# Four linked edits to a fused graph-aggregation and attention kernel: where p is built, how lookups are picked, and two schedules

### What does this kernel compute?

```python
# ctx: (2, 1024, 1024); x: (2, 512, 1024); w = fside, (2, 512, 512), for both weights; blocks 1 to 3 use w[1]
idx = top_k(-squared_distances(ctx), 8)          # per batch, 1024 points
for i in range(4):                               # four blocks, batch of 2
    shortcut = points
    p = where(points >= 0, points, 0.01 * points)
    g = take_along_axis(p, idx)                  # 8 neighbours of each point
    points = (w[min(i, 1)] @ p + sum_k(w[min(i, 1)] @ g)) / 9 + shortcut
# second part: 30 nearest points, spherical coordinates of (x, y, z) differences
idx = top_k(pd, 30)
rel = pts[idx] - pts                             # the "lookups"
feat = [rho, theta, phi, and each minus their mean]
h = three times lrelu(batch_norm(h @ W.T))       # 6 -> 6 -> 3 -> 1, the "network"
att = softmax(h[..., 0])                         # over the 30 neighbours
out = x + sum_k(att * x[idx])
```

### What does the change do?

p is no longer built in separate buffers of 32-bit halves but in the memory of its own high and low parts: `p_first` and `p_second` are names for the memory of `pts_h` and `pts_l`; only the first four tiles still start elsewhere. The waits that kept the old buffers apart are gone. The lookups' picks take a whole tile of 30 neighbours from two banks at once, three instructions where there were six. The list of network steps has 47 slots in place of 51, T0 follows it directly, and the spreads are dealt out differently at the end: those of slots 115 to 119 go before the aggregation, the rest are divided by chunk. The order of ScalarE's work ahead of the iterations, and two slot tables, are changed as well.

```diff
...
+        with nc.sbuf_tensor("p_first", [P, KT, N], F32) as p_first:
+            pass
...
-        with nc.sbuf_tensor("q_all", [P, KT, N], F32) as q_all:
+        with nc.sbuf_tensor("p_second", [P, KT, N], F32) as p_second:
...
-        scratch = sb("scratch", [P, 11 * U + 2 * HALF], F32)
+        scratch = sb("scratch", [P, 6 * N], F32)
...
-        oh_r = scratch[:, 1440:1500].bitcast(BF16).rearrange("p (k r) -> p k r", k=KH)
+        oh_r = scratch[:, 6000:6120].bitcast(BF16).rearrange("p (k r) -> p k r", k=K1)
...
-        pick = scratch[:, 2012:2372].rearrange("p (k j r) -> p k j r", k=KH, j=3)
+        pick = scratch[:, 5280:6000].rearrange("p (k j r) -> p k j r", k=K1, j=3)
...
-        N2 = 2 * CT * 5
...
-        def p32(n):
-            if n < 2 * CT:
-                return x_flat[:, 4 * N + n % CT * HALF:4 * N + (n % CT + 1) * HALF]
-            return scratch[:, 11 * U + (n % 2) * HALF:11 * U + (n % 2 + 1) * HALF]
...
-        def q32(n):
-            if n < 2 * CT:
-                return x_flat[:, 7 * N + n % 2 * HALF:7 * N + (n % 2 + 1) * HALF]
-            if n < N2:
-                return q_all[:, n % NT, 0:HALF]
-            return more[:, 3, (n % 2) * HALF:(n % 2 + 1) * HALF]
+        AHEAD = 4
...
+        def parts(n):
+            m = n % NT
+            if n < AHEAD:
+                a = x_flat[:, 4 * N + n * HALF:4 * N + (n + 1) * HALF]
+                return a, x_flat[:, 7 * N + n % 2 * HALF:7 * N + (n % 2 + 1) * HALF], a
+            return p_first[:, m, 0:HALF], p_second[:, m, 0:HALF], p_second[:, m, 0:HALF]
...
-        ADJ_AT = {3: (8, 9), 6: (10, 11), 8: (12, 13), 12: (14, 15)}
+        ADJ_AT = {3: (8, 9), 6: (10, 11), 9: (12, 13), 14: (14, 15)}
...
-        ROWS_AT = {32: 0, 35: 1, 38: 2, 44: 3}
+        ROWS_AT = {30: 0, 33: 1, 36: 2, 44: 3}
...
-               ((8, 1),), ((9, 0),), ((9, 1),), ((9, 2),), (10,), (), (11,), (12,), (13,), (14,), (15,), (16,), ((21, 0),),
-               (17,), (18,), ((21, 1),), (19, 20), (22,), (24,), (25,), (26,), (27,), (28,), (29,), (31,), (30,), (32,),
-               (33,), (34,), (35,), (37,), (38,), (39,), (40,), (41, 42), (44,), (45,), (46,), (47,), (48,)]
+               ((8, 1),), ((9, 0),), ((9, 1),), ((9, 2),), (10,), (11,), (12,), (13,), (14,), (15,), (16,), ((21, 0),),
+               (17,), (18,), ((21, 1),), (19, 20), (22,), (24, 25), (26,), (27,), (28,), (29,), (31,), (30,), (32,),
+               (33,), (34,), (35,), (37, 38), (39,), (40,), (41, 42), (44, 45), (46,), (47,), (48,)]
...
-        T0 = max(M0 + len(NET), 16 * ITS - NT - 6)
+        T0 = M0 + len(NET)
...
-            return range(min(S_END + TAIL * i, CHUNKS * NG), min(S_END + TAIL * (i + 1), CHUNKS * NG))
...
+            c, t = i // CH, i % CH
+            if c == 0:
+                n = 2 * NG - S_END
+                return range(S_END + n * t // CH // 2 * 2, S_END + n * (t + 1) // CH // 2 * 2)
+            return range(NG * (c + 1) + TAIL * t, NG * (c + 1) + TAIL * (t + 1)) if c < CHUNKS - 1 else range(0)
...
-                sp.wait_ge(s_p1, 2 * CT)
+                sp.wait_ge(s_p1, AHEAD)
...
-                pool.tensor_tensor(p32(n), p32(n), q32(n), ALU.subtract).then_inc(s_p32, 1)
+                a, b, p = parts(n)
+                pool.tensor_tensor(p, a, b, ALU.subtract).then_inc(s_p32, 1)
...
-                pool.tensor_tensor(p_l[:, m, :], p32(n), p_h[:, m, :].bitcast(F32), ALU.subtract).then_inc(s_p1, 1)
+                pool.tensor_tensor(p_l[:, m, :], parts(n)[2], p_h[:, m, :].bitcast(F32), ALU.subtract).then_inc(s_p1, 1)
...
-                if n == NT:
-                    act.wait_ge(s_sqmm, 2 * NH)
-                if n == N2:
-                    act.wait_ge(s_look, 2 * TILES)
-                if 0 < n < N2 and m == 0:
+                if n and m == 0:
...
-                if n >= 2 * CT:
-                    act.wait_ge(s_p1, n - 1)
-                else:
-                    if n >= 2:
-                        act.wait_ge(s_p32, n - 1)
-                    if n >= CT:
-                        act.wait_ge(s_p1, n - CT + 1)
+                if 2 <= n < AHEAD:
+                    act.wait_ge(s_p32, n - 1)
+                a, b_, _ = parts(n)
...
-                act.activation(p32(n), src, ACT.Relu).then_inc(s_pr, 1)
-                act.activation(q32(n), src, ACT.Relu, scale=-SLOPE0).then_inc(s_pr, 1)
+                act.activation(a, src, ACT.Relu).then_inc(s_pr, 1)
+                act.activation(b_, src, ACT.Relu, scale=-SLOPE0).then_inc(s_pr, 1)
...
-                act.copy(p_h[:, n % NT, :], p32(n)).then_inc(s_p0, 1)
+                act.copy(p_h[:, n % NT, :], parts(n)[2]).then_inc(s_p0, 1)
...
+            act.wait_ge(s_g, NT + 3)
+            p_high(0)
+            p_high(1)
...
+                    if 16 * it + j > S0:
+                        spread_out(2 * (16 * it + j - S0) - 2)
...
-            def pick_r(u):
-                T, k0 = u // 2, (u % 2) * KH
+            def pick_r(T):
...
-                link(dve.tensor_tensor(oh_r, r_all[:, T, k0:k0 + KH].unsqueeze(2).to_broadcast([P, KH, AB]),
-                                       iota_r[:, 0:AB].unsqueeze(1).to_broadcast([P, KH, AB]), ALU.is_equal))
-                dve.wait_ge(s_look, u + 1)
-                dve.tensor_tensor(pick, bank[6 + u % 2][:, 0:3 * KH * AB]
-                                  .rearrange("p (k j r) -> p k j r", k=KH, j=3),
-                                  oh_r.unsqueeze(2).to_broadcast([P, KH, 3, AB]), ALU.mult).then_inc(s_pick, 1)
-                dve.wait_ge(s_pick, u + 1)
-                link(dve.tensor_reduce(near[:, :, T, k0:k0 + KH], pick.rearrange("p k j r -> p j k r"),
-                                       AX_X, ALU.add))
+                link(dve.tensor_tensor(oh_r, r_all[:, T, 0:K1].unsqueeze(2).to_broadcast([P, K1, AB]),
+                                       iota_r[:, 0:AB].unsqueeze(1).to_broadcast([P, K1, AB]), ALU.is_equal))
+                dve.wait_ge(s_look, 2 * T + 2)
+                dve.tensor_tensor(pick.rearrange("p (h k) j r -> p h k j r", h=2),
+                                  two[:, :, 0:3 * KH * AB].rearrange("p h (k j r) -> p h k j r", k=KH, j=3),
+                                  oh_r.rearrange("p (h k) r -> p h k r", h=2).unsqueeze(3)
+                                  .to_broadcast([P, 2, KH, 3, AB]), ALU.mult).then_inc(s_pick, 1)
+                dve.wait_ge(s_pick, T + 1)
+                link(dve.tensor_reduce(near[:, :, T, :], pick.rearrange("p k j r -> p j k r"), AX_X, ALU.add))
...
-                    dve.wait_ge(s_p1, 2 * CT * ITS)
...
-                for u in (2 * (g - G0) - 4, 2 * (g - G0) - 3):
-                    if 0 <= u < 2 * TILES:
-                        pick_r(u)
+                if 0 <= g - G0 - 2 < TILES:
+                    pick_r(g - G0 - 2)
...
-                    pe.wait_ge(s_pick, u - 1)
+                    pe.wait_ge(s_pick, u // 2)
...
+                    if 16 * it + j > S0:
+                        spread(2 * (16 * it + j - S0) - 2)
```

More of the change, by code:

```diff
@@ L848, in _ @@
             gram_out(11)
+            act.wait_ge(s_g, NT + 3)
+            p_high(0)
+            p_high(1)
             adjacency(6)
[L851 to L855, removed]
+            p_high(2)
+            p_high(3)
             mirror_out(11)
@@ L858, in _ @@
             nbr_out(5)
+            p_halves(4)
+            p_halves(5)
+            mirror_out(12)
+            gram_out(13)
+            p_halves(6)
+            p_halves(7)
+            mirror_out(13)
+            gram_out(14)
             p_high(4)
             p_high(5)
[L861 to L864, removed]
+            mirror_out(14)
+            gram_out(15)
             adjacency(7)
-            mirror_out(13)
             p_high(6)
             p_high(7)
-            gram_out(14)
-            mirror_out(14)
-            gram_out(15)
             nbr_out(6)
```

### What does the profiler show before the change?

One profiled execution on the slowest core, in us unless ns is written; L12 is line 12 of the kernel. 1 busy time (PEld: TensorE's weight loads), 2 busy tenths in 40 slices (PEclk: granted clock), 3 DMA queues, 4 the chain that ended last, 5 costly groups with the idle time before them and its releaser, 6 DMA issues.

```text
span 769.8 us, 13026 instructions
## 1 busy us (share of the span) xinstructions
PE 725.2 (94%) x5434; PEld 595.1 (77%) x5434; DVE 589.1 (77%) x876; ACT 294.8 (38%) x497; POOL 253.0 (33%) x216
## 2 busy tenths in 40 slices
PE   6999998998999898999899998998998898999998
PEld 5789887886788686788778886876876686777776
DVE  4799998897699799777986886755653697888741
ACT  7455456365424244100422253463444133333320
POOL 3179638836416246200640262262172000000000
PEclk9999999999999998989999999998998998999999
DMA  9500201100000124355300000000000000010101
GB/s 355 140 2 5 106 1 30 53 28 1 0 1 1 56 75 162 125 176 166 130 2 1 1 0 1 1 0 1 0 1 1 0 2 1 29 43 28 41 30 55
DMA packets 21419, 35.66 MB, mean 46 GB/s; under 512 B 10096, under 2 KB 10096, under 8 KB 21360
## 3 DMA queue, kind: packets, MB, share of 16 engines
q1 hardware_dynamic: 20832, 33.78, 13.1%
q10 hardware_dynamic: 528, 1.05, 0.4%
HBM read 30.50 MB, written 4.33 MB: 45 GB/s over the span
## 4 chain that ended last, share of the span: by engine, by line
PE 61%; POOL 15%; ACT 11%; DVE 9%; issue 3%; DMA 1%; ACTq 0%; SPq 0%; DVEq 0%; POOLq 0%
PE bank L1440 23%; POOL scratch L485 7%; POOL pts_l L490 7%; PE bank L1487 5%; PE bank L1578 4%; PE bank L1545 4%; PE bank L1580 4%; PE bank L1579 4%; ACT scratch L701 3%; PE bank L1351 3%; PE bank L1353 3%; PE bank L1352 3%; PE bank L1462 2%; PE bank L1463 2%; PE bank L1464 2%
## 5 line engine op out<-in xcount | busy, mean ns | idle before, releaser
L1440 PE MATMUL bank<-nbr,pts_h 128*128 128x512 f32 x512 | 208.5, 407 | 12.0 <-POOL pts_l L490 11.9
L1440 PE MATMUL bank<-nbr,pts_l 128*128 128x512 f32 x512 | 205.1, 401 | 0.0
L1440 PEld LDWEIGHTS bank<-nbr,pts_h 128*128 128x128 f32 x512 | 99.8, 195 | 37.9 <-POOL pts_l L490 16.3
L715 ACT CAST pts_h<-bank 128x512 fp32r<-128x512 f32 x64 | 37.2, 587 | 207.2 <-PE bank L1440 207.2
L1440 PEld LDWEIGHTS bank<-nbr,pts_l 128*128 128x128 f32 x512 | 99.8, 195 | 20.7 <-issue 0.2
L1462 PE MATMUL bank<-wT,pts_h 128*128 128x512 f32 x256 | 104.5, 408 | 0.0
L1463 PE MATMUL bank<-wT,pts_h 128*128 128x512 f32 x256 | 102.1, 399 | 0.0
L1464 PE MATMUL bank<-wT,pts_l 128*128 128x512 f32 x256 | 101.7, 397 | 0.0
L970 DVE TENSOR_TENSOR pts_l<-bank,pts_h 128x512 fp32r<-128x512 f32 x64 | 43.9, 687 | 65.2 <-ACT pts_h L715 64.9
L485 POOL TENSOR_TENSOR scratch<-scratch,q_all 128x512 f32<-128x512 f32 x32 | 42.3, 1327 | 112.6 <-ACT q_all L702 112.6
L1351 PE MATMUL bank<-pts_h 128*128 128x512 f32 (+3 forms) x192 | 69.9, 364 | 7.5 <-DVE pts_l L913 7.1
(11 more groups left out here) (201 smaller groups left out, 1338.4 us busy)
## 6 DMA issues: line engine op xcount, KB each, us to landing
more<-a_rows SPq DMA_DIRECT2D x17, 480.0 KB, 4.4
scratch<-a_rows SPq DMA_DIRECT2D x15, 480.0 KB, 4.4
X<-in_ctx SPq DMA_DIRECT2D x12, 512.0 KB, 6.2
out_dram<-X SPq DMA_DIRECT2D x16, 256.0 KB, 2.0
more<-in_ctx SPq DMA_DIRECT2D x4, 512.0 KB, 5.7
X<-in_x SPq DMA_DIRECT2D x2, 1024.0 KB, 5.1
X<-in_x SPq DMA_DIRECT2D x1, 1536.0 KB, 8.2
w_raw<-in_fside_BxSxS SPq DMA_DIRECT2D x1, 1024.0 KB, 11.4
```

The source lines that it names most:

```text
L1440: mm = pe.matmul(bank[u % 3][:], p[:, m, t * P:(t + 1) * P], nbr[b][:, m, hf * HALF:(hf + 1) * HALF], start=(m == 0 and part_ == 0), stop= ...
```

### How long did it take before?

| what | value |
|---|---|
| time, median of 3 | 770.29 us |
| the profiled execution's own time | 771.61 us |
| its span in the profile | 769.8 us |
| TensorE matmul busy | 725.2 us (94%) |
| VectorE busy | 589.1 us (77%) |
| ScalarE busy | 294.8 us (38%) |
| GpSimd busy | 253.0 us (33%) |
| mean granted TensorE clock | 0.965 |
| chain that ended last | PE 61%, POOL 15%, ACT 11%, DVE 9%, issue 3% |

### What did the forecast say?

TensorE was taken to set the time, with its idle time and half clock to be won. The terms 11.9 + 9 + 3 + 3 - 4, about 23 us, off 770.3 gave 747 us, range 736 to 760.

### Faster or slower?

Change in run time: -3.3%.

The kernel after takes 745.11 us (median of 4 runs, 744.61 to 748.21) against 770.97 us for the kernel before beside it; the ratio is 0.9671, 95% interval [0.964, 0.9702].

What follows compares the result with a forecast made beforehand.

Steps and rivals of the forecast that it cites:

- the ring of buffers: Building p: ScalarE's halves wait for the low part two tiles back; GpSimd waits 1.3 of 3.9 us a tile.
- The waits for the low part: TensorE's matmuls wait 11.9 us at seven places for GpSimd's low part of p; these waits should go.
- The half clock behind the stalls: TensorE's granted clock falls behind each wait for a low part; 9 us put on winning this back.
- VectorE takes back 4 us while the selections run: VectorE, busy 82.7 of 90 us during the selections, takes back about 4 us of the early stalls' gain.
- The picks: Lookups on VectorE: a tile's picks go from 3.0 to an estimated 2.4 us; TensorE gets perhaps 3 us.
- The earlier network: Network ends four or five slots earlier, hiding part of the 3.4 us one-hot wait and its clock dip: 3 us.
- The way to a slower time: Lookups wait for whole merged picks, 0.7 us stall and clock dip in 16 tiles: about 776 us; slower, chance 0.04.

### Why was the prediction right?

The forecast was 747 us, range 736 to 760, faster; measured were 745.1 us against 771.0, a gain of 25.9 us. The main cause is the one it named: the ring of buffers in which ScalarE could not start a tile of p before GpSimd had finished the low part two tiles back. Two runs show it from both sides. With p in place alone, and nothing else of the change, the kernel took 746.0 us against 769.6, which is the whole gain within what can be measured. With the whole change and only that one wait put back it took 763.8 us, 18.7 us more than without it: 12.0 us of that is time without a matmul and 6.6 us clock.

That the sum came out within 2 us is partly luck, as errors in its terms cancelled. For p in place the forecast had 11.9 us of waits and 9 us of clock less 4 us taken back by VectorE, 16.9 us; measured were 23.6. For the picks and the network it had 6 us; together they brought 4.9 us. For the orders of work it had nothing; they cost 3.9 us. These differences are taken between kernels timed at different times, beside which the kernel before took 769.6 to 771.0 us.

- **The waits for the low part, 11.9 us.** Right in mechanism: with p in place alone none of them is left, and GpSimd's tile went from 3.9 to 2.6 us. The time without a matmul fell from 769.8 - 725.2 = 44.6 us to 32.9 us, by 11.7, but that match is chance. 3.4 us more went, which TensorE had waited for adjacency diagonals between 160 and 195 us (GpSimd makes them between tiles of p), and some 3.5 us of other waits were added, mostly at the lookups (10.7 us against 8.7). One of the forecast's figures does not show the ring: of the 112.6 us that GpSimd's join idled over 32 tiles, 81 us were three long waits, each before the first tile of an iteration, and 31.6 us the 24 short ones. With the whole change the join idles 207.3 us, and TensorE's matmuls wait 0.1 us at the aggregations.
- **The half clock behind the stalls, put at 9 us.** About right for what it named. Length times missing clock, in the four places of the kernel before where a clock dip follows these waits, is some 10 us. In all, full clock lost, as (1 - mean granted clock) x span, is 26.9 us before, 12.6 us with p in place alone and 10.4 us after: 14 us from p alone, 16 us in all, more than half of what the traces differ by. The difference is not all due to the ring. 1.7 us stood behind the wait for diagonals (clock 0.88 from 183 to 197 us). 5.3 us lie at two places where the waits are the same in both kernels and only the clock differs: 0.91 and 1.00 around a wait of 2.7 us ahead of the iterations, 0.86 and 1.00 at the start of the tail. Against these, some 3 us more are lost elsewhere. And one pair of traces overstates it: the profiled execution before has the lowest clock of its kernel (0.965, others up to 0.971), so its span is 26.6 us longer than that with p in place alone, where the medians differ by 23.6. The two levels, 1.2 and 2.4 GHz, are as the Trainium skill has them (TensorE: Matmul & The Clock Gate, "What's actually happening"). Its section "A second HAM failure mode: psum-queue depth-cycling" tells of another kernel, in which frequent short idles between groups of matmuls let the clock go back and forth between them; this case's trace agrees that short waits can do it, but here single waits of 1.7 to 2.6 us, tens of microseconds apart, were enough.
- **VectorE takes back 4 us while the selections run.** The size was right and the place wrong. With p in place alone, iterations 0 and 1 went from 113.7 to 106.9 us and iteration 2 from 69.1 to 66.0 us, 9.9 us in all, with TensorE busy 106.86 of 106.90 us in the first stretch: a busy share of 92% on VectorE there was no sign that TensorE could not go faster. VectorE took 3.9 us back one iteration later, at the lookups, where iteration 3 grew from 91.5 to 95.4 us and TensorE's idle time in it from 4.8 to 7.1 us.
- **The picks, put at 3 us.** Too small in the changed kernel: with half tiles the time was 752.5 us, 7.4 us more, with an interval clear of the whole change's. A pick by whole tiles takes 0.907 + 0.903 + 0.669 = 2.5 us (an estimated 2.4 had been said), and iteration 3 takes 91.5 us with it and 95.8 us with halves. So the picks give back what VectorE would take once p is in place. The other 3 us come and go with the clock in iteration 7, where no pick runs, and by the 4.9 us for picks and network together the picks alone would be nearer 3 to 5 us. The multiply fits a fixed part of 2 x 532 - 907 = 157 ns and about 1.04 ns per element. The Trainium skill (GPSIMD Engine Reference, "3.1 Elementwise — side-by-side cycle accounting") gives about 156 ns for a VectorE instruction's dispatch and about one cycle per element, at 0.96 GHz, and this case's multiply agrees.
- **The earlier network, put at 3 us.** With the old slots the kernel took 746.8 us, 1.7 us more, and 3.0 us more from the projections of iteration 6 to the end. The sign is as forecast, but the intervals overlap, so a gain in the time is not shown.
- **The orders: a term that was missing.** The prediction gave ScalarE's new order ahead of the iterations no time. It costs 3.6 us: with the old order put back into the changed kernel the time was 741.5 us. High parts of tiles 4 and 5 come behind two rows of the gram, GpSimd waits 3.4 us for them with the gram's diagonals queued behind, and TensorE waits 5.6 us for the diagonals. The two slot tables made no difference that could be measured (741.2 us with them undone as well).
- **The way to a slower time**, a stall at each tile because the merged pick holds both banks, did not come: the last projections with lookups took 40.5 us after and 39.9 before, and the merged pick was faster than picks by halves in the same kernel. The stalls became fewer and longer: in iteration 3 TensorE waited 4.7 us in ten waits before, 0.8 us at most, and 4.7 us in four after, 1.9 us at most.

What stays open: why TensorE's clock falls in one execution and not in another of the same kernel, and why it falls or not behind waits of the same length. The five executions with ScalarE's old order went from 739.4 us at a mean clock of 0.991 to 746.3 us at 0.979, so terms of 2 or 3 us from one profile here are no more than rough, and the split of the picks' gain is one of them.

### What carries over to other kernels?

When an engine in the middle of a chain shows a regular idle gap, one per tile and of one length, look for a ring: a buffer that the producer waits for, released by the consumer's last step. Here 1.3 us in each 3.9 us were taken out by building the tile in the memory that it ends in. Price a stall of TensorE at its own length plus the half clock behind it, which here was about as much again (some 10 us beside 11.9). A side engine can cost nothing until the main one gets faster: picks by halves on VectorE were free before, and cost about 4 us once p was built in place. Before moving work in one engine's list, look at what stands behind it in the queue of the engine that waits for it.

### What did the runs show of the hardware?

- TensorE's granted clock fell to half after stalls of about 2 us, though the matmuls before and behind them were dense: at 463.9 us the kernel before waits 2.15 us after a long full run, and between 466 and 471 us the granted clock is 0.66. The shortest wait for a low part with a dip behind it took 1.65 us (at 254 us, clock 0.72 over the next 6 us).
- The same wait does not always bring the dip: a wait of 2.7 us at about 125 us has a clock of 0.91 around it (120 to 140 us) in the kernel before and 1.00 with p in place alone.
- The same program loses a different amount of clock from run to run, 0.979 to 0.991 on average with ScalarE's old order, which was worth 6.9 us.
- Held-up work in ScalarE's queue shows as TensorE waits elsewhere: with the ring put back, the copy of the transposed indices came 4.6 us late (line 804), against 1.9 us without it, though the ring has nothing to do with those indices.
